# ScalarE takes over the squares of the queries, and the order of an attention step is written anew

### What does this kernel compute?

```python
xn = ln(x, g_norm)
q = (xn @ Wq).reshape(b, n, HEADS, DIM_HEAD).transpose(0, 2, 1, 3)
k, v = ...                                   # 129 keys, one head
q = l2norm(q) * q_scale                      # l2norm: t / max(sqrt(sum(t * t)), 1e-12)
k = l2norm(k) * k_scale
sim = einsum('bhid,bjd->bhij', q, k) * 8.0 + attn_bias
sim = where(causal, -huge, sim); sim = where(mask, sim, -huge)
attn = softmax(sim, axis=-1)
out = einsum('bhij,bjd->bhid', attn, v).transpose(0, 2, 1, 3).reshape(b, n, 1024)
y = ln(out @ Wout, g_out)                    # then: x + experts(y)
```

### What was edited?

- `square_q` moves from GpSimd to ScalarE, which reads bank 4 a second time, right behind `keep_q`, and writes `sq`. GpSimd loses its 32 multiplications of 128x512.
- Bank 4 is therefore free only when the square is done: TensorE's `queries` and `turn_pn` now wait for `q_squared` and not for `q_kept`.
- The order of a step is written anew for all four engines. On TensorE, `scores(0)` moves from the end of the step before to the step in which VectorE uses it, next to `scores(1)`; `turn_pn` and `turn_sums` go to the end. On VectorE `invert(0)` and `invert(1)` move ahead of `scores(2)` and `scores(3)`; `norms` stays behind `scores(3)`. On GpSimd `norm_p(2)` and `norm_p(3)` move behind the border of a step (`norm_p(2, 3)`), with the masks of the second half. On ScalarE `exp(2)` moves to the end of the step, and in step 17 `square_y(0)` stands behind `keep_oT(1)` and `exp(3)`.
- `prepare(1)` moves to the end of the step on TensorE and ScalarE, and behind `norms` on VectorE.

```diff
--- before.py
+++ after.py
@@ -444,33 +444,24 @@
                         heads = slice(c * HC, (c + 1) * HC)
                         need(pool, biased, NCH * (b - 2) + c + 1)
                         nc.gpsimd.tensor_tensor(biasm[:, b % 2, heads, :], bias[:, heads, :],
-                                                madd[:, b:b + 1, :].to_broadcast([P, HC, KEYS]), ALU.add).then_inc(biasm_first if c == 0 else biasm_made, 1)
-
-                def square_q(c):
-                    if on(0):
-                        half = slice(c * HALF * P, (c + 1) * HALF * P)
-                        pool.wait_ge(q_kept, 2 * t + c + 1)
-                        need(pool, sumsq_made, t)
-                        nc.gpsimd.tensor_tensor(sq[:, half], qT[:, p, half], qT[:, p, half], ALU.mult).then_inc(q_squared, 1)
-
-                def norm_p(c):
-                    if on(2):
-                        b = t - 2
+                                                madd[:, b:b + 1, :].to_broadcast([P, HC, KEYS]), ALU.add).then_inc(biasm_first if c < 2 else biasm_made, 1)
+
+                def norm_p(c, back):
+                    if on(back):
+                        b = t - back
                         pool.wait_ge(inv_made, NCH * b + c + 1)
                         heads = slice(c * HC, (c + 1) * HC)
-                        v = Pb[:, p, heads, :]
-                        nc.gpsimd.tensor_tensor(v, v, spread(inv[:, p, heads], KEYS), ALU.mult).then_inc(p_normed, 1)
-
+                        v = Pb[:, b % 2, heads, :]
+                        nc.gpsimd.tensor_tensor(v, v, spread(inv[:, b % 2, heads], KEYS), ALU.mult).then_inc(p_normed, 1)
+
+                norm_p(2, 3)
+                add_mask(2, 2)
                 add_mask(0, 0)
-                add_mask(1, 1)
-                norm_p(0)
-                square_q(0)
-                add_mask(2, 1)
-                norm_p(1)
-                norm_p(2)
-                add_mask(3, 1)
-                norm_p(3)
-                square_q(1)
+                norm_p(3, 3)
+                add_mask(3, 2)
+                norm_p(0, 2)
+                add_mask(1, 0)
+                norm_p(1, 2)
 
             run_steps(pool, step)
 
@@ -592,9 +583,17 @@
                         half = slice(c * HALF * P, (c + 1) * HALF * P)
                         act.wait_ge(q_made, 2 * t + c + 1)
                         need(act, scored, NCH * (t - 2) + 2 * c + 2)
-                        need(act, q_squared, 2 * (t - 2) + c + 1)
                         nc.scalar.activation(qT[:, p, half].rearrange("p (k s) -> p k s", k=HALF),
                                              bank[4][:, :].rearrange("p (k s) -> p k s", k=HALF)[:, :, ::-1], ACT.Copy).then_inc(q_kept, 1)
+
+                def square_q(c):
+                    if on(0):
+                        half = slice(c * HALF * P, (c + 1) * HALF * P)
+                        need(act, sumsq_made, t)
+                        if t == 0:
+                            act.wait_ge(mask_made, 1)
+                        nc.scalar.activation(sq[:, half].rearrange("p (k s) -> p k s", k=HALF),
+                                             bank[4][:, :].rearrange("p (k s) -> p k s", k=HALF)[:, :, ::-1], ACT.Square).then_inc(q_squared, 1)
 
                 def exp(c, back):
                     if on(back):
@@ -636,24 +635,26 @@
                         nc.scalar.activation(oT[:, b % 2, g * HALF * P:(g + 1) * HALF * P].rearrange("p (k s) -> p k s", k=HALF),
                                              bank[6][:, :].rearrange("p (k s) -> p k s", k=HALF)[:, :, ::-1], ACT.Copy).then_inc(oT_kept, 1)
 
-                exp(2, 2)
+                keep_q(0)
+                keep_pT(0)
+                square_q(0)
+                keep_oT(1, 3)
+                exp(3, 2)
                 if t == NB + 1:
                     square_y(0)
-                keep_q(0)
-                keep_oT(1, 3)
-                exp(3, 2)
+                keep_pT(1)
+                keep_q(1)
+                square_q(1)
                 prepare(0)
-                keep_q(1)
+                exp(0, 1)
+                keep_pT(2)
+                exp(1, 1)
+                keep_sums()
+                keep_oT(0, 2)
+                keep_pT(3)
+                keep_pn()
                 prepare(1)
-                keep_pT(0)
-                exp(0, 1)
-                keep_pT(1)
-                exp(1, 1)
-                keep_pT(2)
-                keep_oT(0, 2)
-                keep_sums()
-                keep_pn()
-                keep_pT(3)
+                exp(2, 1)
 
             run_steps(act, step)
 
@@ -847,10 +848,11 @@
                         n = NCH * (t - 1) + c
                         dve.wait_ge(scored, n + 1)
                         if c == 0:
-                            dve.wait_ge(biasm_first, t)
                             dve.wait_ge(rnorm_made, t)
+                        if c < 2:
+                            dve.wait_ge(biasm_first, 2 * (t - 1) + c + 1)
                         else:
-                            dve.wait_ge(biasm_made, (NCH - 1) * (t - 1) + c)
+                            dve.wait_ge(biasm_made, 2 * (t - 1) + c - 1)
                         need(dve, p_turned, NCH * (t - 3) + c + 1)
                         need(dve, pn_turned, t - 2)
                         for k in range(HC):
@@ -903,13 +905,13 @@
                 scores(1)
                 invert(3, 2)
                 prepare(0)
-                prepare(1)
                 keep_y()
+                invert(0, 1)
                 scores(2)
-                invert(0, 1)
+                invert(1, 1)
                 scores(3)
                 norms()
-                invert(1, 1)
+                prepare(1)
                 invert(2, 1)
                 if t == NB + 1:
                     scale_y(0)
@@ -1145,7 +1147,7 @@
                     if on(0):
                         if t == 0 and c == 0:
                             pe.wait_ge(expert_down, len(EARLY))
-                        need(pe, q_kept, 2 * t + c)
+                        need(pe, q_squared, 2 * t + c)
                         if c == 0:
                             need(pe, pn_kept, t - 2)
                         for k in range(HALF):
@@ -1161,7 +1163,7 @@
                 def turn_pn():
                     if on(2):
                         pe.wait_ge(p_normed, NCH * (t - 1))
-                        pe.wait_ge(q_kept, 2 * min(t + 1, NB))
+                        pe.wait_ge(q_squared, 2 * min(t + 1, NB))
                         need(pe, pn_kept, t - 2)
                         turn(bank[4][0:H, 0:P], Pb[:, p, :, S]).then_inc(pn_turned, 1)
 
@@ -1221,24 +1223,24 @@
                         turn(bank[7][:, P:2 * P], sums_sb[:, :]).then_inc(sums_turned, 1)
 
                 queries(0)
+                turn_p(0)
+                mix(3, 3)
+                scores(0, 1)
                 scores(1, 1)
+                turn_p(1)
+                queries(1)
                 prepare(0)
-                mix(3, 3)
-                turn_p(0)
-                queries(1)
-                prepare(1)
                 project()
-                turn_p(1)
+                turn_p(2)
+                mix(0, 2)
                 scores(2, 1)
-                mix(0, 2)
-                scores(3, 1)
-                turn_p(2)
                 mix(1, 2)
-                turn_pn()
                 sum_squares()
                 turn_p(3)
+                scores(3, 1)
                 turn_sums()
-                scores(0, 0)
+                turn_pn()
+                prepare(1)
                 mix(2, 2)
 
             run_steps(pe, step)
```

### What did one profiled run look like?

How to read it: one execution, slowest core, us unless ns; L and a number is a source line. 1 busy time by engine, 2 the same in 40 slices (tenths; PEclk the granted TensorE clock), 3 DMA queues, 4 the chain that set the end, 5 groups by cost and what they waited for, 6 DMA issues and landing times.

```text
span 476.7 us, 10080 instructions
## 1 busy us (share of the span) xinstructions
PE 363.0 (76%) x2917; PEld 300.2 (63%) x2918; DVE 334.5 (70%) x1065; ACT 267.5 (56%) x889; POOL 273.9 (57%) x283
## 2 busy tenths in 40 slices
PE   0018685699999999999999947818952999999940
PEld 0017574566777776777777635718952998998940
DVE  2986956799999999999999956574530555555524
ACT  1115444878888888889888862314530454444410
POOL 5813755488888888878878721207773144344440
PEclk9999787899999999999999988558995999999995
DMA  6511759000000000000000000001112122112109
GB/s 182 151 52 47 226 118 142 0 2 2 1 2 2 1 3 0 2 3 1 1 3 1 2 1 1 0 0 45 52 56 57 31 61 61 51 50 57 48 14 257
DMA packets 32263, 21.29 MB, mean 45 GB/s; under 512 B 4288, under 2 KB 30938, under 8 KB 32222
## 3 DMA queue, kind: packets, MB, share of 16 engines
q1 hardware_dynamic: 24928, 14.23, 12.7%
q0 software_dynamic: 2240, 4.23, 2.6%
q10 hardware_dynamic: 5054, 2.33, 1.9%
HBM read 12.95 MB, written 8.21 MB: 44 GB/s over the span
## 4 chain that ended last, share of the span: by engine, by line
PE 59%; DVE 23%; issue 5%; DMA 4%; POOL 4%; ACT 3%; ACTq 1%; POOLq 0%; DVEq 0%
PE bank L1051 44%; PE bank L1048 15%; DVE rn L718 3%; DVE norm_in L717 3%; POOL sent_rows L495 2%; DVE stat L743 2%; DMA xnT<-result_rows 2%; DVE norm_in L712 1%; DMA q_space<-in_L_cond_g_dram 1%; DVE norm_in L716 1%; DVE rn L714 1%; ACT p_space L605 1%; DVE biasm_space L784 1%; DVE stat L717 1%; DVE xn L744 1%
## 5 line engine op out<-in xcount | busy, mean ns | idle before, releaser
L605 ACT ACTIVATE p_space<-p_space,low 128x129 f32<-128x129 f32 x256 | 99.2, 393 | 5.9 <-DVE low L863 5.9
L446 POOL TENSOR_TENSOR biasm_space<-bias,madd 128x516 f32<-128x516 f32 x64 | 75.5, 1190 | 4.5 <-issue 4.5
L462 POOL TENSOR_TENSOR p_space<-p_space,inv 128x516 f32<-128x516 f32 x64 | 66.3, 1046 | 20.4 <-DVE inv L871 20.4
L859 DVE SCALAR_TENSOR_TENSOR p_space<-bank,rn,biasm_space 128x129 f32<-128x129 f32 x256 | 71.7, 343 | 5.0 <-PE bank L1051 4.2
L501 POOL DMA_INDIRECT result_rows<-oT_space,dest_ring x38 | 37.3, 983 | 61.6 <-DVE dest_ring L1031 58.6
L676 ACT ACTIVATE biasm_space<-bank 128x384 f32<-128x384 f32 x54 | 26.5, 491 | 55.4 <-PE bank L1048 55.4
L454 POOL TENSOR_TENSOR sq<-q_space 128x512 f32<-128x512 f32 x32 | 33.4, 1044 | 33.3 <-ACT q_space L596 33.3
L605 ACT ACTIVATION_READ_ACCUMULATOR p_space<-p_space,low 128x1 f32 x256 | 48.8, 190 | 0.0
L1048 PE MATMUL bank<-ident,p_space 128*128 128x128 f32 (+1 forms) x272 | 46.3, 286 | 1.4 <-POOL p_space L462 1.4
L1051 PE MATMUL bank<-DT,biasm_space 128*128 (+1 forms) x324 | 45.6, 277 | 1.3 <-ACT biasm_space L676 1.3
L1051 PE MATMUL bank<-GH,yh 128*128 (+1 forms) x108 | 40.5, 375 | 7.5 <-DVE yl L1002 7.5
(11 more groups left out here) (203 smaller groups left out, 773.9 us busy)
## 6 DMA issues: line engine op xcount, KB each, us to landing
sent_rows<-fill_row SPq DMA_DIRECT2D x1, 2470.0 KB, 17.2
q_space<-sent_rows SPq DMA_DIRECT2D x38, 65.0 KB, 1.9
xs<-in_x_dram SPq DMA_DIRECT2D x4, 256.0 KB, 6.6
bias<-bias_rows SPq DMA_DIRECT2D x1, 1024.0 KB, 6.0
xn<-result_rows SPq DMA_DIRECT2D x4, 256.0 KB, 5.6
xnT<-result_rows ACTq DMA_DIRECT2D x4, 256.0 KB, 6.2
out_dram<-xs SPq DMA_DIRECT2D x4, 256.0 KB, 3.0
o_space<-in_L_ffn_rd_dram SPq DMA_DIRECT2D x5, 176.0 KB, 3.4
```

Of the source, the lines that this page charges most:

```text
L446: nc.gpsimd.tensor_tensor(biasm[:, b % 2, heads, :], bias[:, heads, :], madd[:, b:b + 1, :].to_broadcast([P, HC, KEYS]), ALU.add).then_inc ...
L462: nc.gpsimd.tensor_tensor(v, v, spread(inv[:, p, heads], KEYS), ALU.mult).then_inc(p_normed, 1)
L605: last = nc.scalar.activation(v, v, ACT.Exp, bias=low[:, b % 2, h:h + 1], accum_out=den[:, b % 2, h:h + 1])
L859: last = nc.vector.scalar_tensor_tensor(Pb[:, q, h, :], src, rn[:, q, h:h + 1], biasm[:, q, h, :], ALU.mult, ALU.add)
```

### What were the times without the change?

| | |
|---|---|
| median of 3 runs | 476.39 us (474.61 to 478.66) |
| the profiled execution's own time | 478.46 us |
| its span, first to last instruction | 476.7 us |
| mean granted TensorE clock | 0.914 of full speed |
| busy: PE / DVE / ACT / POOL | 363.0 / 334.5 / 267.5 / 273.9 us |
| first `queries` of step 0, first `queries` of step 3 | 59.89, 100.40 us |
| first instruction of TensorE's step 16 | 267.02 us |
| first expert tile on TensorE | 323.19 us |

### What did the forecast say?

The prediction took TensorE's list, plus waits for rn from VectorE-GpSimd collisions, as the steady bound. Steady steps -8.4, start +0.5 and end -5.85 sum to -13.7, from 476.4 to 462.7 us, range 458 to 473.

### Did it help?

The edit saved 2.6% of the run time.

The changed kernel takes **464.55 us** (median of 6 runs, 462.70 to 465.97) where the kernel before took 477.21 (6 runs, 474.61 to 478.66): ratio 0.9737, 95% interval 0.9699 to 0.9775. Run again beside the last experiments it took 463.72 (5 runs), ratio 0.9713, 0.9690 to 0.9736. The prediction was 462.7 us, range 458 to 473.

The account below looks back on a forecast made before the run.

Parts of the forecast that it names:

- What bounds the kernel: Steps 3 to 15: TensorE's list is the floor, 12.38 us a step; waits for rn from VectorE-GpSimd collisions cost 5.0 us.
- TensorE's list: Steady steps: moving groups lowers the floor from 12.38 to 12.17 us; with the waits gone, steps 3 to 15 take 8.4 less.
- The pair of scores: TensorE, each steady step: two groups of scores in a row save 0.21 us.
- The lower bound of 12.07: TensorE's steady step, in us, if the queries' better neighbour is a gain of its own.
- ScalarE: Steady step: list of 11.3 of 12.17 us, some 0.9 slack, squares of 0.47 to 0.58, no table load.
- VectorE and GpSimd: Steady step: GpSimd rests beside the norms, rn has 1.2 us of slack, and the 5.0 us of waits go.
- The start: Steps 0 to 2: 0.5 us more, bounds -1.5 and +3.
- both hand-overs: Step 0: queries(1) wait for the first square (1.1 us); expert(5)'s low part on VectorE stands behind the norms (2.5).
- The end: Step 16 to gain_y: with keep_oT(1) ahead of square_y(0) in step 17, 5.85 us less; bounds 1 and 6.5.
- Sum: Whole kernel: -8.4 + 0.5 - 5.85 = -13.7 us, from a median of 476.4 to 462.7.

Follow-up runs that it names:

- experiment 1: Kernel before, old order, with only the squares moved from GpSimd to ScalarE, right behind each keep_q: 476.19 us, ratio 0.9974.
- experiment 4: Changed kernel with GpSimd's add_mask(2) and add_mask(3) ahead of norm_p(2), beside the norms: 472.01 us, ratio 0.9871 against the kernel before.
- experiment 9: Changed kernel with TensorE alone reordered to scores(0), mix(3), scores(1), splitting the pair of scores: 466.51 us, ratio 0.9776 against the kernel before.
- experiment 7: Changed kernel with every square done twice on ScalarE, the first into a tile nobody reads: 467.91 us, ratio 0.9810 against the kernel before.
- experiment 2: Changed order of all four engines, but the squares given back to GpSimd behind norm_p(2) and norm_p(3): 480.41 us, ratio 1.0050 against the kernel before.
- experiment 5: Changed kernel with prepare(0) and prepare(1), the expert's preparation, back at their old places: 459.67 us, ratio 0.9653 against the kernel before.
- experiment 3: Kernel before with one edit, square_y(0) behind keep_oT(1) and exp(3) on ScalarE in step 17: 473.68 us, ratio 0.9917.

### Why the prediction held, step by step

**What bounds the kernel: right.** The wait for `rn` made by collisions was the loss in the steady steps, and the squares cost by where they stood: experiment 1 ends the collisions by taking the squares from GpSimd, experiment 4 brings them back with masks. The rule of the page "SBUF — State Buffer" of the Trainium skill, section "Who interferes with whom", holds here to 0.03 us (a link of 1.11 us that ends with the mask beside it).

**TensorE's list: mis-sized.** The term was 8.4 us and measures 10.15. The floor is 12.04, not 12.17. The pair of scores gives 0.20 (experiment 9; 0.21 was forecast). The other 0.13 lies in what the prediction held for nothing, the new neighbours: queries(0) now stand ahead of transposes of their own form and cost 1.00, not 1.09, and `turn_sums` and `turn_pn` stand together (0.16 and 0.21, where they cost 0.23 and 0.22 apart). That is 0.17 in all, of which 0.04 is lost again at other borders. The lower bound of 12.07 was meant for this and still lay 0.03 above.

**ScalarE: right.** Squares of 0.58 at a pitch of 0.48, no load of a table, and some 0.8 us of slack (experiment 7).

**VectorE and GpSimd: right.** Links of 0.17, GpSimd idle from 187.07 to 190.04 around norms from 187.61 to 189.87; `rn` is ready 1.19 us before the projection starts (1.2 forecast). Of that some 0.26 go to the hand-over (experiment 2), and the 0.9 that are left are what experiment 4 used up.

**The start: the step that failed.** Forecast +0.5, bounds -1.5 and +3; it is +3.7 and +4.7. The prediction had named both hand-overs and sized them wrong. Step 0 was to grow by 2.4 and grew by 4.6 (9.28 to 13.84): the waits for the square (1.17) and for `GL` (1.83) fall where TensorE is at half clock, and its own work there takes 2.07 for queries of 1.06 to 1.16. Some 1.1 us of it is the clock: in experiment 9, whose step 0 has the same code, it was granted 0.72 instead of 0.50 and the step took 12.70. Step 1 was to be 1.3 shorter and is 0.2 longer (18.52 to 18.71): the wait of 4.62 is gone, but 3.98 us for `GL` came in its place, behind scores(3) and the norms, which end at 89.36. In experiment 5 the wait for the square and that of 3.98 are gone, and `GL` is waited for 2.42 at most.

**The end: right mechanism, size by the clock.** Forecast -5.85; -5.49 at full clock, -4.11 in the first execution. The steps of the reckoning came: a wait for `rn` of 0.74 in step 16, a projection of 2.05, mix(1) waiting 1.26 (1.3 forecast), `gain_y` at 24.11 (23.75 forecast). The forecast took full clock for granted behind that wait, and the first execution didn't have it (25.49). Experiment 3 gives 3.5 of it in the old order.

**Sum.** In the three stretches +3.7 - 10.15 - 4.1 = -10.6 in the first execution and +4.7 - 10.2 - 5.5 = -11.0 in the second, against -13.7. The timed runs give -12.7 and -13.6 (477.21 to 464.55, 477.30 to 463.72). So 2 to 3 us of the forecast's hit are luck: in its own stretches it was 2.7 to 3.1 too good. The start was 3.2 to 4.2 too good and the end 0.4 to 1.7, and the steps gave back 1.75 that nobody had forecast. The profiled executions differ by 2 us more in front of step 0, where the code is the same, but that stretch took anything from 57.66 to 59.89 in the twelve executions, and the one behind `gain_y` from 178.71 to 180.39. Whether the timed runs' 2 to 3 us lie there as well stays open: of the kernel before there is one profiled execution, and its 59.89 is the longest of the twelve.

**Why so little alone and so much together.** The square alone gives 1.1 us and the order alone costs 3.1. Together they give 13: the collisions go (0.3 a step in experiment 1, 4 us), the order then takes the step from 12.50 to 12.04 (6.1 us), the end gives 4 to 5.5, and the start takes 3.7 to 4.7 of it back. That makes 10.6 to 11; the rest up to 13 lies outside these stretches, as said above.

### What carries over to other kernels?

Ask of each GpSimd instruction what VectorE does beside it: small instructions with two inputs in SBUF last as long as their GpSimd neighbour, so where GpSimd's work stands can matter more than how long it is. When steady work is reordered by hand, go through the first and last steps apart: what stands late in the new order (here the expert's low parts behind the norms) can be waited for at once: this start grew by 3.7 to 4.7 us, and putting that work back took it away. On TensorE put groups of one form together; two groups of scores side by side were worth 0.20 us of a step of 12.

### What did the runs show that was not expected?

- Thirteen steps without any wait of TensorE differ by 0.02 us between two executions (156.47 and 156.45), while starts and ends of the same kernel differ by 1.0 and 1.4 us. Both differences go with the granted clock: 0.91 and 0.79 in step 2 (11.66 and 12.67 us), 0.54 and 1.00 behind mix(1)'s wait.
- The granted clock after an idle time of 1.26 us isn't the same in each execution: 0.54 in one, 1.00 in another, with TensorE busy for 3.63 of the 4.90 us before in the one and 3.63 of 4.89 in the other. What decides it stays open.
- A kernel's VectorE total fell by 31 us without an instruction less. An engine's busy time in the profile can hold waiting for another engine.
